# Row copies of the first five stretches moved to GpSimd's queue, and three steps of the last stretch placed at earlier flags

## The edit

For stretches 0 to 4 the copies of the three rows are issued by GpSimd, on semaphores of their own, in its program behind the load of pair q + 5, where q is the last pair of stretch 0, or, for the other four, the first pair behind the stretch. From stretch 5 on SyncE issues them as before. In the last stretch VectorE takes the sums of the stretch before off after flag 15 (before: 20), copies the turned rows after flag 18 (25) and splits the weighed ones after flag 22 (30).

```diff
+HEAD = 5
@@
+        head_ld = [sem(f"head_ld{i}") for i in range(4)]
@@
         def rows_due(u, i):
-            return 16 * R * sum(len(row_pieces(v)) > i for v in range(u + 1))
+            return 16 * R * sum(len(row_pieces(v)) > i for v in range(HEAD if u >= HEAD else 0, u + 1))
+
+        def rows_sem(u, i):
+            return head_ld[i] if u < HEAD else rows_ld[i]
@@ SyncE
-                place_rows(u)
+                if u >= HEAD:
+                    place_rows(u)
@@ GpSimd
+            def place_rows(u):
+                pool.wait_ge(rowst_in, u + 1)
+                for i, (_, at, n) in enumerate(row_pieces(u)):
+                    for k in range(R):
+                        pool.dma_start(off[J + k:J + k + 1, at:at + n * IB].rearrange("k (t i) -> k t i", i=IB),
+                                     rowst[k:k + 1, :].unsqueeze(1).to_broadcast([1, n, IB])).then_inc(head_ld[i], 16)
+
             for q in range(TOTAL):
...
                 if b >= 2 and k == 5:
                     power(b - 2)
+                for u in range(HEAD):
+                    if q == first_pair(u + 1) - (u == 0):
+                        place_rows(u)
@@ VectorE, last stretch
-                if r == 20:
+                if r == 15:
                     evac(U - 2)
-                if r == 25:
+                if r == 18:
                     copy_x1T(last - 1)
-                if r == 30:
+                if r == 22:
                     split_yz(last - 1)
@@ ScalarE (take_rows)
-                        act.wait_ge(rows_ld[i], rows_due(u - 1, i))
+                        act.wait_ge(rows_sem(u - 1, i), rows_due(u - 1, i))
@@ TensorE (add)
-                        pe.wait_ge(rows_ld[i], rows_due(u, i))
+                        pe.wait_ge(rows_sem(u, i), rows_due(u, i))
```

## What the kernel has to compute

```python
# layer 0
scores = (x @ W @ a1)[:, None] + (ent @ W @ a2)[None, :]
e = where(scores > 0, scores, 0.2 * scores)
e = where(adj > 0, e, NEG_BIG)
h = elu(softmax(e, axis=1) @ ent + x)
x = layernorm(x + h)
# layer 1
a = (adj == 1)
x1 = a @ x / a.sum(axis=1, keepdims=True)
x = layernorm(x + concat([x1, x], axis=1) @ weight + bias)
```

## The kernel as it stood

| | |
|---|---|
| time, median of 3 runs | 1535.14 us (1533.86 to 1536.94) |
| profiled execution | 1536.38 us, span 1534.6 us |
| TensorE (matmul) busy | 1336.6 us, 87% |
| ScalarE busy | 1118.8 us, 73% |
| VectorE busy | 1055.8 us, 69% |
| GpSimd busy | 320.3 us, 21% |
| queue of GpSimd's DMAs (q0) | 216.30 MB, 74.9% of 16 engines' span |
| queue of SyncE's and ScalarE's DMAs (q1) | 80.87 MB, 18.3% |

### One profiled run, no edit

The page is one execution under the profiler, slowest core; times in us unless marked ns, Lnnn a source line. Parts: engine busy times, 40 slices in busy tenths (PEclk is TensorE's granted clock), DMA queues, the critical chain, the costliest instruction groups (busy, mean ns, idle before and its releaser), DMA issues.

```text
span 1534.6 us, 42377 instructions
## 1 busy us (share of the span) xinstructions
PE 1336.6 (87%) x18313; PEld 720.3 (47%) x18576; DVE 1055.8 (69%) x1690; ACT 1118.8 (73%) x1086; POOL 320.3 (21%) x552
## 2 busy tenths in 40 slices
PE   6578779979999898989999999989998699998894
PEld 3233333334333443434343334334343249998894
DVE  7856987967897789779877977897785532422422
ACT  0678888979999999999999998999899670000000
POOL 1111422232232223222322232232222100000000
PEclk9799999999999999999999999999999899999997
DMA  7968989999999999999999999999979978897870
GB/s 194 193 116 155 212 188 209 181 187 180 208 183 225 177 199 189 210 197 183 217 195 199 172 224 187 196 184 221 179 141 193 216 147 258 309 318 251 272 241 22
DMA packets 133763, 304.11 MB, mean 198 GB/s; under 512 B 29465, under 2 KB 29529, under 8 KB 133321
## 3 DMA queue, kind: packets, MB, share of 16 engines
q0 software_dynamic: 74944, 216.30, 74.9%
q1 hardware_dynamic: 56329, 80.87, 18.3%
q10 hardware_dynamic: 2304, 4.20, 0.7%
HBM read 386.88 MB, written 66.91 MB: 296 GB/s over the span
## 4 chain that ended last, share of the span: by engine, by line
issue 31%; PE 27%; ACT 19%; DVE 12%; DMA 9%; POOL 1%; SPq 1%; DVEq 0%; ACTq 0%; POOLq 0%
PE ps L1003 18%; ACT prob L810 15%; PE ps L991 6%; DMA edge<-adj_t 4%; DVE best L541 3%; ACT ps L801 3%; DMA off<-rowst 2%; DVE off L526 2%; DMA x_d<-ya 2%; PE ps L1053 2%; DVE ps L548 1%; PE ps L974 1%; DVE edge L536 1%; POOL mom L406 0%; PE ps L939 0%
## 5 line engine op out<-in xcount | busy, mean ns | idle before, releaser
L810 ACT ACTIVATE prob<-ps,t_lo 125x1024 f32<-125x1024 f32 x528 | 580.0, 1101 | 80.5 <-PE ps L991 79.4
L1003 PE MATMUL ps<-prob,ent 125*32 125x256 f32 x8448 | 575.7, 391 | 14.7 <-ACT denT L819 14.7
L801 ACT ACTIVATE ps<-s_bc,t_hi 125x1024 f32<-125x1024 f32 x477 | 533.1, 1118 | 14.8
L1003 PEld LDWEIGHTS ps<-prob,ent 125*32 125x32 f32 x8448 | 222.9, 110 | 340.1 <-issue 179.5
L991 PE MATMUL ps<-off,negrow 128*128 128x512 bf16 x793 | 265.3, 390 | 111.9 <-DMA off<-rowst 36.9
L1003 PE MATMUL ps<-prob,ones 125*32 125x256 f32 x4224 | 329.1, 384 | 0.0
L541 DVE TENSOR_TENSOR best<-best,off 125x2048 bf16<-125x2048 bf16 x264 | 321.3, 1217 | 1.1
L526 DVE TENSOR_SCALAR off<-adjb,code 125x1024 bf16<-125x1024 bf16 x528 | 237.2, 491 | 44.3 <-PE ps L991 42.6
L424 POOL DMA_DIRECT2D edges<-edge x214 | 116.6, 545 | 675.7 <-DVE edge L536 675.7
L1053 PE MATMUL ps<-adjb,off 125*128 125x129 f16 x4224 | 245.4, 222 | 8.2 <-DVE ps L772 8.2
L1053 PEld LDWEIGHTS ps<-adjb,off 125*128 125x128 fp8e4 x4224 | 244.8, 99 | 8.7 <-issue 8.5
(11 more groups left out here) (121 smaller groups left out, 453.1 us busy)
## 6 DMA issues: line engine op xcount, KB each, us to landing
adjb<-adj_t POOLq DMA_DIRECT2D x264, 512.0 KB, 10.7
edges<-edge POOLq DMA_DIRECT2D x231, 256.0 KB, 8.8
off<-edges SPq DMA_DIRECT2D x77, 768.0 KB, 5.1
edge<-adj_t POOLq DMA_DIRECT2D x33, 512.0 KB, 10.9
s_bc<-s_row SPq DMA_DIRECT2D x8, 512.0 KB, 8.4
ent<-ent_t SPq DMA_DIRECT2D x2, 1056.0 KB, 6.7
off<-rowst SPq DMA_DIRECT2D x66, 32.0 KB
x_d<-x SPq DMA_DIRECT2D x8, 260.0 KB, 8.0
```

The source lines that it names most:

```text
L801: A.activation(score[g % 2][0:J], s_bc[0:J, b % 2, :], ACT.Relu, bias=t_hi[0:J, jt:jt + 1]).then_inc(relu_in, 1)
L810: A.activation(prob[0:J, g % PROBS, :], score[g % 2][0:J], ACT.Exp, bias=t_lo[0:J, jt:jt + 1]).then_inc(prob_in, 1)
L1003: ins = M(ps[r * COL:(r + 1) * COL, 4 + k // 2, k % 2 * QUART:(k % 2 + 1) * QUART], side, pr[:, r * QUART:(r + 1) * QUART], start=fresh an ...
```

## A guess before measuring

TensorE's standing still in the head and last stretch was taken as lost for good, with matmul after matmul behind; 12.5 us (last stretch) + 16 (head) = 28.5 us less gave 1507 us, range 1494 to 1521.

## Measured

Change in run time: -1.7%.

The changed kernel takes 1509.29 us (median of 4 runs, 1505.8 to 1510.26) against 1535.47 for the kernel before: 26.2 us less, ratio 0.983 with a 95% interval of 0.981 to 0.985.

A forecast was written before the change was run, and what follows sets the result against it.

The forecast's parts named there:

- the last stretch: Last stretch: earlier flags remove TensorE's waits of 10.74 us for the sums and 1.76 for the turned rows; 12.5 us less.
- the new limit: Last stretch: the flags end some 20 us before the last scores, so they do not become the limit.
- the head: First five stretches: GpSimd's row copies land some 4 us after issue, not 8.2; 20 us less, 16 net.
- the net: Head: held-back loads let VectorE run short, little gain counted for the fifth stretch; 16 us of 20 remain.
- slack in block 0: Block 0: VectorE waits there for TensorE's sums, which gives it slack against the held-back loads.
- The way to the other side: Head: copies queue behind GpSimd's loads, landing no sooner; 35 us lost against 12.5 gained, 1558 us; chance of slower 0.05.
- Its second half: Head, in the way to the other side: each of five stops costs the sweep some 7 us of loads, 35 us lost.

The follow-up runs named there:

- the head alone: The changed kernel with the last stretch's three steps back at flags 20, 25 and 30, GpSimd copying for five stretches: 1522.02 us against 1534.06 for the kernel before.

## Review

### Why the prediction was right, and by which sum

The forecast was 1507 us, in a range of 1494 to 1521, and 1509.3 us were measured, 26.2 us less than before. The total was right, the shares were not: of one term less than half came, and 5.4 us that were in no sum made up for more than half of what was missing. That the two come close to cancelling is luck.

The main cause is the last stretch: with its three steps at the earlier flags alone the kernel took 1521.24 us against 1534.06, 12.8 us less. The prediction held that TensorE's waits there, 10.7 us for the sums and 1.8 us for the turned rows, would go because VectorE comes to these steps late only by their place between flags that are paced by loads, and that the matmuls of layer 1 behind them keep what is won: 12.5 us. Both waits are gone in the trace, and the exponentials of the last stretch gain 13.85 us (of 528 tiles, 6.97 us ahead of the kernel before at tile 506, 20.82 at tile 527, the last). The 1.3 us more are what followed the two waits: these are the windows (length, busy us of TensorE and its weight loads, VectorE, ScalarE, GpSimd, granted clock of TensorE, DMA) of the kernel before in and behind the longer wait,

```profile
1196.00:1207.00 11.00, 0.27 (x2) 0.28 (x3) 5.71 (x7) 2.22 (x3) 2.69 (x5) 0.72 1.06 213
1207.00:1212.00 5.00, 4.84 (x35) 1.98 (x39) 2.45 (x2) 2.33 (x3) 1.08 (x2) 0.59 1.06 214
```

and of the changed kernel at the same tiles:

```profile
1189.00:1194.00 5.00, 4.91 (x60) 2.10 (x58) 2.53 (x4) 4.93 (x6) 1.08 (x2) 1.00 1.06 214
```

Behind 11 us in which TensorE did nearly nothing its granted clock was 0.59 of full on the mean of the next 5 us, so it was at 1.2 GHz for most of them, and the next tile took 3.18 us; without the wait the clock stays at 1.00, the 2.4 GHz, and a tile takes 2.18 us. That is 1.0 of the 1.3 us; the tile of the second wait, 4.44 us long and so 2.26 over, holds another half microsecond beyond the wait's 1.76. That the flags would not become the new limit came true by little: the last one now ends at 1230.2 us, 2.8 us ahead of the last tile's scores (before: 1235.9, 18.0 us ahead).

The second term was the head: row copies that GpSimd issues while its loads stand still were to land 4 us behind their issue instead of 8 or more, 20 us gross for five stretches and 16 net. The mechanism was right. From the rows' making to TensorE's weight load for the first matmul that needs them the five stretches took 45.9 us and take 29.4 now, 16.5 us gross. Each gains 1.0 to 4.6 us where about 4 were forecast, since the copies are there 4.3 to 6.9 us behind their issue. The first stretch gains least; around its copies the loads still ran, at 203 GB/s against 216 before, where the third had 34 against 185. That the quiet of the loads does it, without the other queue, is shown: with SyncE's copies as before, and GpSimd only made to wait at the same places, the five took 28.4 us. The Trainium skill's page "DMA: Bandwidth & Descriptors", section "Issuing engines are not separate DMA queues", says that DMAs of all issuing engines run on the same 16 DMA engines and interleave there; this case agrees, since the landing time followed the loads in flight and not the issuer.

The step that failed is the net. The prediction said that held-back loads would cost little, because VectorE has slack in block 0. That held for three stretches: TensorE was 15.6 us ahead of the kernel before when the fourth opened, and 17.8 at tile 60, near the end of block 0's 66. But the fourth and fifth stop fall into the sweeps of the stretches behind (17 and 16 pairs, at about 3.1 and 2.5 us each), and there VectorE has little slack: it waits 5.3 and 7.5 us for loads that went out late, TensorE waits 7.9 us for the maximum and 5.1 us for a relu, and at tile 100, in the second block, it is 5.0 us ahead. So 12.8 us of 17.8 were given back, where the prediction had 4 of 20. With only three stretches on GpSimd the two waits for VectorE are gone and the lead at tile 100 is 15.5 and 11.0 us in two traces, although the fourth and fifth copies are slow again; the time of that kernel (1522.3 us, twice) is that of the head with five (1522.0). So that the two stops take the lead at tile 100 is shown; how much of it would have reached the end without them is not, and with the different ends taken off the times put it at 1 to 3 us, within their spread. What the quicker copies are worth in the end is 6.6 us, where 16 had been forecast: the head alone took 1522.02 us against 1534.06, 12.0 us less, of which 5.4 are the term below. The kernel with the loads held and the copies left with SyncE, whose end is the old one, agrees with 6.5 us (1527.59 against 1534.06).

The term that was missing lies behind the last output store: from its start to the end of the span it was 8.7 us, and is 3.3. What is shorter is GpSimd's closing DRAIN, 10.77 us before and 5.38 after; the span ends 0.2 us behind it in both. It has nothing to do with row copies. 30 DMAs to a scratch tensor, issued by GpSimd in the kernel before, give nearly the same end (3.5 us, a DRAIN of 5.54) and 6.5 us less time; 30 on SyncE, added to the changed kernel, leave its end at 3.3 us and take 1507.8 us. The sum from the traces is then 13.85 (last stretch) + 7.0 (head, as the lead stands at tile 506) + 5.4 (end) = 26.3 us, against 26.5 between the two spans; these are leads of one trace over one other, which must add up to about that, so the sum is no second proof. By the times of the single runs it is 12.8 for the last stretch and 12.0 for the head with the end, 24.8 of 26.2 us, which is within their intervals.

The way to the other side, copies that queue behind GpSimd's own loads and land no sooner, did not come about, because GpSimd stops at the copies and its queue runs empty. Its second half, a sweep short of loads, did come about, and at two of the five places it cost TensorE time. Why GpSimd's DRAIN is shorter with more DMAs on GpSimd stays open; no run shows what it does.

### What to carry to other kernels

A step that another engine waits for, placed by count between operations that are paced by loads, is worth moving to the earliest place where its inputs are there: the wait in the trace is the gain, and a little more where the clock falls during it. A small copy that lands late among bulk loads can be hurried by pausing the loads, but only where the consumer of the loads has slack: look at each place by itself for the engine that sets the pace one stage later. And when a change is made of parts, time the parts: here a right total stood on a head worth less than half of its estimate and on 5.4 us that were in no sum.

### What the runs showed of the hardware

The stretch from the last output store's start to the end of the span depends on the program: 8.7 us in the three kernels without extra DMAs on GpSimd (before, last stretch alone, loads held), 6.5 in both traces with 12 more, 3.3 in the three kernels with 30 row copies there, 3.5 with 30 scratch copies. It goes with GpSimd's closing DRAIN: 10.77 us in the first three, 8.57 and 8.56, 5.38 and 5.54. That is about 0.18 us less for each DMA, over these three points; nothing shows that it goes on so, or that it does not depend on how the number happens to fall. The Trainium skill's page "Runtime: NRT & Kernel Launch", section "The ~15µs preamble/postamble breakdown", lists a barrier, a reset of semaphores and a reset of the DMA rings behind a kernel; these traces end with the kernel's own last semaphores, and what changes lies ahead of them, so no run here shows any of the three.

A wait for a load can be named after another engine: the 5.29 us of VectorE before its sweep at 163.88 us carry TensorE's name, while the load of that very pair was issued at 156.08 us, behind GpSimd's stop, and landed at 163.78.
